# One decoder layer on one core: two constants of the plan that orders its instructions, the hop between engines and the early allowance

**Profiler page.** One profiled execution on the slowest core, in us unless ns is written; L12 is line 12 of the kernel. 1 busy time (PEld: TensorE's weight loads), 2 busy tenths in 40 slices (PEclk: granted clock), 3 DMA queues, 4 the chain that ended last, 5 costly groups with the idle time before them and its releaser, 6 DMA issues.

```text
span 3726.1 us, 45496 instructions
## 1 busy us (share of the span) xinstructions
PE 3341.0 (90%) x17537; PEld 2351.4 (63%) x17537; DVE 2109.4 (57%) x4050; ACT 1367.2 (37%) x2406; POOL 770.1 (21%) x633
## 2 busy tenths in 40 slices
PE   5768888899997998899999799889999979889998
PEld 4645544578874555468887455446888745447887
DVE  6555665647654557544765455755566544644554
ACT  1123444433322533443332243453333244453332
POOL 1013021123222130112223112001223313002331
PEclk9878888999997898889999789888999979899999
DMA  2011111011121120101111212001111122101211
GB/s 74 1 32 53 38 43 37 12 54 57 46 60 55 47 64 27 37 24 54 54 51 52 67 39 68 25 26 35 49 57 52 57 66 69 51 25 54 60 57 45
DMA packets 127433, 174.52 MB, mean 47 GB/s; under 512 B 20244, under 2 KB 90022, under 8 KB 127206
## 3 DMA queue, kind: packets, MB, share of 16 engines
q1 hardware_dynamic: 127218, 171.62, 15.8%
HBM read 147.42 MB, written 24.15 MB: 46 GB/s over the span
## 4 chain that ended last, share of the span: by engine, by line
PE 70%; DVE 8%; ACT 4%; issue 2%; DMA 1%; SPq 1%; POOL 0%; DVEq 0%; ACTq 0%; POOLq 0%
PE PS L1327 19%; PE PS L1341 18%; PE PS L981 6%; PE PS L1243 5%; PE PS L1221 3%; PE PS L1191 3%; DVE mx L1838 3%; PE PS L1274 2%; PE PS L1102 1%; ACT pt L1464 1%; PE PS L1206 1%; PE PS L1255 1%; PE PS L1088 1%; PE PS L1064 1%; ACT qs L1452 1%
## 5 line engine op out<-in xcount | busy, mean ns | idle before, releaser
L1341 PE MATMUL PS<-mid,w 128*128 128x512 f32 x3072 | 784.7, 392 | 0.0
L1496 ACT ACTIVATE mid_in<-PS,eb 128x512 f32<-128x512 f32 x512 | 353.2, 690 | 1005.5 <-PE PS L1327 1005.5
L1341 PEld LDWEIGHTS PS<-mid,w 128*128 128x128 f32 x3072 | 581.6, 189 | 123.0
L1838 DVE TENSOR_REDUCE mx<-PS 128x2 f32<-128x308 f32 (+7 forms) x704 | 460.3, 703 | 278.5 <-PE PS L1195 176.7
L1464 ACT ACTIVATE pt<-PS 128x512 f32<-128x512 f32 (+4 forms) x1024 | 458.2, 524 | 350.0 <-PE PS L1221 196.6
L1985 DVE CAST mid<-mid_in 128x512 fp32r<-128x512 f32 x512 | 231.3, 452 | 577.2 <-ACT mid_in L1496 576.5
L1191 PE MATMUL PS<-keys,qs 96*128 96x154 bf16 (+4 forms) x1280 | 302.6, 340 | 148.5 <-DVE mx L1838 65.5
L1987 DVE TENSOR_TENSOR mid<-mid_in,mid 128x512 fp32r<-128x512 f32 x512 | 382.3, 747 | 17.6
L1221 PE MATMUL PS<-qs,keys 99*128 99x512 bf16 (+4 forms) x1024 | 305.8, 365 | 51.6 <-ACT pt L1464 32.3
L2114 POOL TENSOR_TENSOR w<-w_in,w 128x512 fp32r<-128x512 f32 x128 | 213.8, 1672 | 502.0 <-ACT w L1488 502.0
L1191 PEld LDWEIGHTS PS<-keys,qs 96*128 96x128 bf16 x1280 | 110.5, 109 | 315.1 <-DVE mx L1838 125.3
(11 more groups left out here) (250 smaller groups left out, 4987.4 us busy)
## 6 DMA issues: line engine op xcount, KB each, us to landing
w_in<-in_L_ffn_e_w SPq DMA_DIRECT2D x128, 256.0 KB, 2.8
w1a_in<-in_L_ffn_e_w SPq DMA_DIRECT2D x64, 256.0 KB, 2.7
w1b_in<-in_L_ffn_e_w SPq DMA_DIRECT2D x64, 256.0 KB, 3.1
keys<-k_store SPq DMA_DIRECT2D x48, 192.0 KB, 3.2
raw<-w_store SPq DMA_DIRECT2D x32, 256.0 KB, 3.6
oT<-w_store SPq DMA_DIRECT2D x32, 256.0 KB, 3.6
xq_store<-parts SPq DMA_DIRECT2D x16, 384.0 KB, 2.4
qs<-xq_store SPq DMA_DIRECT2D x32, 192.0 KB, 3.3
```

What stands on the lines that cost most here:

```text
L1341: m = nc.tensor.matmul(banks(use)[:, k * BANK:(k + 1) * BANK], w2[:, f, a, k * P:(k + 1) * P], mid[:, n % (LAG + 1), bb, :], start=(f == 0 ...
L1496: nc.scalar.activation(mid_in[:, n % (LAG + 1), BANK:], PS[:, 6 + n % 2, :], ACT.Gelu, bias=eb1[:, e, f:f + 1]).then_inc(gelu_made, 1)
L1838: nc.vector.tensor_reduce(mx[:, unit(b, s, n) % 2, t, j0:j0 + per], src, AX.X, ALU.max).then_inc(evicted["dve"], 1)
```

**Timings so far.**

| | before |
|---|---|
| median of 3 runs | 3723.5 us (3711.93 to 3735.8) |
| profiled execution, own time | 3727.39 us |
| its span | 3726.1 us |
| TensorE matmul busy | 3341.0 us, 90% |
| VectorE busy | 2109.4 us, 57% |
| ScalarE busy | 1367.2 us, 37% |
| GpSimd busy | 770.1 us, 21% |
| mean granted TensorE clock | 0.907 of full speed |

**Computes.**

```python
x = x + mamba(layernorm(x))              # silu(x@in), sigmoid(x_in@A), scan over 512 tokens' worth of state, @out
x = x + cross_attention(layernorm(x), ctx_1024)          # 16 heads of 16, 154 keys
# _block_fwd on layernorm(x):
h = ln(x) ; q, k, v = h@Wq+bq, h@Wk+bk, h@Wv+bv          # 16 heads, causal softmax
a = attn @ Wo + bo + x
w = softmax over the 2 best of 8 of (ln(a) @ Wr + br)
mid = gelu(ln(a) @ e_w1[e] + e_b1[e])                    # 256 -> 1024, eight experts
x = x + (sum_e w[e] * (mid @ e_w2[e] + e_b2[e]) + a)
```

**Patch.** Two of the plan's constants, on line 56: `HOP` from 0.15 to 0.4 us, `EARLY` from 0.3 to 0.0 us. No instruction's shape and no amount of work is changed; the list of items may come out in another order, and PSUM banks may be handed out otherwise.

```diff
-HOP, EARLY, FETCHED, STORED, LEAD, NEVER = 0.15, 0.3, 4.0, 3.2, 1.25, 1e9
+HOP, EARLY, FETCHED, STORED, LEAD, NEVER = 0.4, 0.0, 4.0, 3.2, 1.25, 1e9
```

**Effect.** Slower: a run takes 0.71% more time than it did.

| | before | after |
|---|---|---|
| median | 3724.3 us (3711.93 to 3735.8, 6 runs) | 3751.91 us (from 3743.23, 6 runs) |
| ratio to before | | 1.0071, 95% interval 1.0051 to 1.0091 |
| profiled span | 3726.1 us | 3750.7 us |
| TensorE matmul busy | 3341.0 us | 3345.2 us |
| span less TensorE busy | 385.1 us | 405.5 us |

One of the six runs after took 5831.79 us at a granted clock of 0.771 and is left out of the ratio. The kernel became slower by 0.7%: 24.6 us in the profiled spans, of which 20.4 are TensorE standing and 4.2 are the same 17537 matmuls taking longer. Each kernel was profiled once, and the six runs of the kernel before spread over 24 us, so this split is rough. That the clock is lower shows over the runs: 0.901 to 0.905 in the five that count after, 0.904 to 0.911 in sixteen of the kernel before.

A forecast was written before the change was run, and what follows sets the result against it. TensorE's in-order queue was taken to bound the kernel, with only its waits in woven stretches movable. 3723.5 us, less 43 of short waits and 10 of clock, plus 15 of new waits, gave about 3685 us, range 3625 to 3760.

The forecast's parts named there:

- the sum: Whole kernel: 3723.5 - 43 (short waits) - 10 (clock) + 15 (new waits) = about 3685 us.
- only the woven stretches: Attention woven with recurrence: TensorE busy 83.12 us of 100, so its waits can move; mixture, busy 100.00, has nothing to win.
- the margin takes away short waits: TensorE's waits for row maxima, exponentials and recurrence, 128.0 us over 149 waits: a third goes, about 43 us.
- the reordering opens 15 us of new waits elsewhere: Elsewhere in TensorE's order, places not named: new waits add 15 us to the time.
- The clock had the wrong sign: TensorE's granted clock: denser stretches win some 10 us, since the busier stretch ran at the higher clock.
- The danger that was named: Recurrence and attention unit ends: chain tails bare after attention, 20 us in each of three woven batches, about 3785 us.

**Why the prediction was wrong.**

The prediction was 3685 us with faster as the likeliest; measured were 3751.91 us, slower by 0.71% (0.51 to 0.91). That lies inside its range of 3625 to 3760 us and inside "within 1%", which had a chance of 0.31, but on the other side of the kernel before. That it lies inside the range is no merit of the sum, which points the other way.

The main cause: the plan lays the first pass of an attention unit (its matrix products of queries and keys) no sooner than a fixed 4.0 us of its own clock behind the fetch of that unit's queries, and the larger margin makes that clock stand where the chip does not. Counted in the two plans for the 52 units behind the first three of each sequence, the matmuls laid between a fetch and its first pass fall short of 5 us (a fetch took 4.0 to 4.6 us from its first issue to its reader's start) by 26.5 us in all before and by 50.4 after. TensorE arrives before the data more often, stands, and mostly starts again at a lower granted clock. Its waits for fetched queries rose from 23.6 to 47.3 us, 19.0 of that rise behind the very first fetch; its whole standing time grew by 20.4 us. With the fetches that these passes wait for left out and TensorE's order kept, the changed kernel took 3696.35 us and the kernel before 3694.07: the distance of 28 us shrank to 2, known to some 10 us. In the profiles 11.6 us of the difference in standing time and 10.1 in the time of the same matmuls went with the fetches.

Point by point:

- That only the woven stretches, attention with the recurrence of the next sequence, have anything to win: right for most of the waits, and for the hundred microseconds of mixture that were looked at, full and at clock 1.00 in both kernels. But three waits of 2.6 to 2.7 us for ScalarE where the mixture begins, and three of 2.9 to 3.9 us for VectorE in the first recurrence, before any attention, are among the new or longer ones.
- That the margin takes away short waits: right in kind, too large in size. Their mean of 0.86 us was called the size of the margin, but the two constants move an item by 0.55 us, and the longest of these waits was 3.4 us. The four kinds, row maxima, exponentials and two of the recurrence, went from 128.0 to 104.0 us, 24 us less; a third, 43 us, was forecast.
- The step that failed is the term "the reordering opens 15 us of new waits elsewhere". With the standing time up by 20.4 us in all while 24.0 went, the new waits are 44.4 us, and 23.7 of them are the waits for fetches. Another 14.2 lie in the two places just named, recurrence for VectorE (1.6 to 9.6 us) and mixture for ScalarE (1.8 to 8.0); either constant alone brings them, and they stayed when the fetches were left out and the distance went. The sum had no term for a DMA, though the waits of the kernel before listed 23.6 us of them and the plan prices a fetch by a constant which neither the diff nor the new margin touches.
- The clock had the wrong sign. Forecast were 10 us won; the same matmuls took 4.2 us longer and the granted clock fell from 0.907 to 0.901. At the 18 unit starts where TensorE stood more than 0.9 us the clock was 0.93 in the 6 us ahead of the wait and 0.64 in the 6 us behind it; with the fetches left out it was 0.93 and 0.85 at the same starts. Without the fetches, 22.7 us of the 55.7 us between the profiled spans came back as shorter matmuls. The Trainium skill, "TensorE: Matmul & The Clock Gate", section "HAM oscillation — how this bites in real kernels", describes a kernel whose matmuls start again at the lower clock after each wait for a DMA. This trace agrees in part: behind 14 of the 18 waits the clock was lower than ahead of them, and behind two, of 2.05 and 2.31 us, it stayed at 1.00.
- The danger that was named, serial chains falling behind so that their tail is laid bare, did not happen. From the last first pass of a sequence to the first matmul of its mixture the time went from 49.3 to 63.6 us in the first sequence, but TensorE stood only 5.2 of them, 6.7 before, and the stretch behind was 16.1 us shorter; in the second it fell from 49.7 to 40.9, and there it was the stretch of the first passes that grew, from 405.1 to 415.3 us. Over these stretches of all four sequences TensorE stood 24.0 us before and 15.3 after.

By constant: with the hop alone at 0.4 the kernel took 3737.11 us (ratio 1.0046), with the early allowance alone at zero 3734.51 us (1.003). The first has longer waits for fetches (37.8 us against 23.6), though its profile, of its fastest run, shows only 5.6 us more standing in all. The second has as long ones as before (23.7 us) and 7.5 us less standing, and lost by the time of the same matmuls (3348.8 us against 3341.0) at a lower clock (a mean of 0.902 over its ten runs against 0.907); what in its order lowers the clock stays open.

The obvious repair did not repair it. With 7.0 us instead of 4.0 allowed for a fetch, the waits for queries fell to 12.3 us and the kernel still took 3745.28 us, because the matmuls took 26.0 us more at a clock of 0.898; the kernel before with the same allowance took 3745.25 us, 20 us more than without. Leaving the fetches out, and their 33 MB of traffic with them, was worth 56 us in the changed order and 31 us in the old one. Laying the reader later was worth 7 us in the one, which is not clear of the noise, and cost 20 in the other.

**What to carry to other kernels.**

When a schedule is computed ahead of time, its constants are tied together: a margin that makes the scheduler's clock stand also takes real work out of the fixed allowances counted on that clock (here one of 4.0 us held 2.0 us of matmuls). Before changing one, list the fixed allowances (fetches, stores, landings) and how much real work, not scheduler time, lies inside each. And judge a new order by standing time and by the busy time of unchanged matmuls together, since an order with 35 us less standing gained only 9 us of span here.

**What the runs showed of the hardware.**

- The granted clock is not settled by standing time. Against the changed kernel, the order with the allowance of 7.0 us stood 35.4 us less and was granted less clock, 0.898 instead of 0.901; the changed order with the fetches left out stood 33.0 us less and was granted more, 0.910.
- At the 18 unit starts with a wait of 0.94 to 4.84 us the granted clock was 0.93 in the 6 us ahead and 0.64 in the 6 us behind; without the fetches 0.93 and 0.85.
- A fetch of queries, three DMAs issued one behind another in 1.80 us, let its reader start 4.0 to 4.6 us after the first issue, at the 18 unit starts that waited for it. A DMA of 64 KB took about as long from issue to landing (3.0 to 3.1 us) as one of 192 KB (3.3 to 3.4 us), by the medians of both kernels. The Trainium skill, "DMA: Bandwidth & Descriptors", section "Anatomy of one DMA — SWDGE (gpsimd) path", says that the fixed cost of a DMA on that path is mostly the wait for the receipt of the last byte. These landings, nearly the same for a third of the bytes, agree with a fixed cost that dominates, though they were issued from the sync queue; what the fixed cost consists of they do not show.
